# A gated graph network on one core: block products, copies and sums in another order

## The diff under test

The order of the seven block products on TensorE becomes A11, S1, S2, A12, S3, A22, S4, with the state's own products in groups of 4, 2 and 6 in place of 4, 4 and 4. ScalarE copies the chain ahead of the casts of the new state; the squares are cast and their rests taken in another order; VectorE transposes ahead of the square sums, and takes the last nodes' rest inside the state update of the next unit. The update gate and the last 12 matmuls of the candidate run with the output half outermost. Three of the 8 block copies go from ScalarE to VectorE, and the other five are spread anew. In the first unit the preparation of w3, w4 and w5 and the sums of the adjacency quarters change places. The hunk left out declares the semaphore `hn_placed`; blank lines are cut.

```diff
--- before.py
+++ after.py
...
@@ -201,6 +202,7 @@
         LAST = UNITS * PAIRS - 1
         COPIED = [(q, (q + step) % Q) for step in (0, 2) for q in range(Q)]
+        PLACED = 3
         SENT = [(q, (q + step) % Q) for step in (1, 3) for q in range(Q)]
         LAST_SENT, LAST_COPIED = SENT[:len(SENT) // 2], COPIED[:len(COPIED) // 2]
         LAST_MOVED = SENT[len(SENT) // 2:] + COPIED[len(COPIED) // 2:]
@@ -431,10 +433,13 @@
                 block_product(u, chain, A11, H11, 1)
                 block_product(u, pair_sum, S1, T1, 2)
-                block_product(u, alone, A12, H21, 1)
                 pe.wait_ge(snap_ready, snaps_before(u) + 1)
                 block_product(u, chain, S2, T2, 2, joins=True)
+                block_product(u, alone, A12, H21, 1)
+
+                pe.wait_ge(snap_ready, snaps_before(u) + 2)
+                block_product(u, chain, S3, T3, 3, joins=True)
                 pe.wait_ge(ht_head_ready, 2 * u + 2)
                 pe.wait_ge(ht_rest_ready, 2 * u + 2)
@@ -442,16 +447,13 @@
                 pe.wait_ge(r_ready, 2 * u)
                 state_products(parity, 0, 4)
-                pe.wait_ge(snap_ready, snaps_before(u) + 2)
-                block_product(u, chain, S3, T3, 3, joins=True)
-                state_products(parity, 4, 8)
-
                 pe.wait_ge(snap_ready, snaps_before(u) + 3)
                 block_product(u, chain, A22, T4, 3, joins=True)
-
-                pe.wait_ge(square_summed, snaps_before(u) + 2)
+                state_products(parity, 4, 6)
+
+                pe.wait_ge(square_summed, snaps_before(u) + 1)
                 block_product(u, pair_sum, S4, H22, 4, joins=True)
-                state_products(parity, 8, 12)
+                state_products(parity, 6, 12)
             def state_products(parity, start, stop):
@@ -469,14 +471,14 @@
             def update_gate(u):
-                for k in range(K):
-
-                    pe.wait_ge(a_head_ready, 4 * u + 3 + k)
-                    pe.wait_ge(a_rest_ready, 4 * u + 3 + k)
-                    for o in range(K):
+                for o in range(K):
+                    for k in range(K):
+                        if o == 0:
+
+                            pe.wait_ge(a_head_ready, 4 * u + 2 * k + 2)
+                            pe.wait_ge(a_rest_ready, 4 * u + 2 * k + 2)
                         last = weigh("w3", ps_r, a_head, a_rest, k, o, last=k == K - 1, joins=True)
-                        if k == K - 1:
-                            last.then_inc(z_done, 1)
+                    last.then_inc(z_done, 1)
             def reset_gate(u):
@@ -554,14 +556,14 @@
                 if setup:
                     pe.wait_ge(w_head_ready, 5)
                     pe.wait_ge(w_rest_ready, 5)
-                for k in range(K):
-
-                    pe.wait_ge(rh_head_ready, 2 * u + k + 1)
-                    pe.wait_ge(rh_rest_ready, 2 * u + k + 1)
-                    for o in range(K):
+                for o in range(K):
+                    for k in range(K):
+                        if o == 0:
+
+                            pe.wait_ge(rh_head_ready, 2 * u + k + 1)
+                            pe.wait_ge(rh_rest_ready, 2 * u + k + 1)
                         last = weigh("u5", ps_v, rh_head, rh_rest, k, o, last=k == K - 1)
-                        if k == K - 1:
-                            last.then_inc(v_done, 1)
+                    last.then_inc(v_done, 1)
@@ -650,6 +652,7 @@
                 else:
                     act.wait_ge(hn_sent, 16 * len(SENT) * u)
                     act.wait_ge(hn_copied, u)
+                    act.wait_ge(hn_placed, u)
             def first_nodes_head(whole):
                 nc.scalar.copy(rows_of(hn_head, slice(H11, H21 + 1)), node_rows(whole, 0, slice(0, C))
@@ -689,7 +692,7 @@
                 pair = i if k_unit == 0 else i + 1
                 final = last_pair and k_unit == UNITS - 1
-                copied = LAST_COPIED if final else COPIED
+                copied = LAST_COPIED if final else COPIED[PLACED:]
                 if not very_first:
                     candidate(u)
                 if isinstance(u, int) and u < PLAIN:
@@ -698,43 +701,38 @@
                         for k in range(K):
                             state_head(u, other, k)
                     aggregation_head(u, 1)
-                    if not very_first:
-                        copy_blocks(u, copied, 0, 7)
-                        for part in range(2):
-                            sums_head(part)
+                    if very_first:
+                        for w in ("w3", "w4", "w5"):
+                            weight_head(w)
+                    else:
+                        copy_blocks(u, copied, 0, 3)
                 else:
                     snap(u, 0, 1)
+                    snap(u, 1, 3)
                     if not ended:
                         state_head(u, other, 0)
-                    snap(u, 1, 4)
+                    elif following:
+                        split_x_t(pair, other)
+                    snap(u, 2, 5)
                     if not ended:
                         state_head(u, other, 1)
-                    elif following:
-                        split_x_t(pair, other)
-                    square_head(u, 0, 0, 1)
-                    snap(u, 2, 5)
-                    copy_blocks(u, copied, 0, 1)
-                    square_head(u, 1, 1, 2)
-                    copy_blocks(u, copied, 1, 1)
                     chain_head(u, 0, 1)
-                    copy_blocks(u, copied, 2, 2)
+                    square_head(u, 0, 0, 2)
+                    square_head(u, 1, 1, 1)
                     square_head(u, 1, 0, 3)
-                    if not final:
-                        copy_blocks(u, copied, 4, 3)
+                    copy_blocks(u, copied, 0, 3)
                 for o in range(K):
                     gate(u, o)
-                    if very_first and o == 0:
-                        weight_head("w4")
-                    elif o == 0 and not very_first and not final:
-                        copy_blocks(u, copied, 7, 1)
+                    if final and o == 0:
+                        copy_blocks(u, copied, 3, 1)
+                    elif not very_first and not final:
+                        copy_blocks(u, copied, 3 + o, 1)
                 for o in range(K):
                     act.wait_ge(r_done, 2 * u + o + 1)
                     nc.scalar.activation(r[:, o, :], ps_r[:, o, :], ACT.Sigmoid, bias=bias[:, 1, o:o + 1]
                                          ).then_inc(r_ready, 1)
-                    if very_first and o == 0:
-                        weight_head("w5")
-                    elif o == 0 and not final:
+                    if o == 0 and not very_first and not final:
                         whole = rows(pair, other) if ended else moved_rows
                         nodes_landed(u, pair, other, ended)
                         first_nodes_head(whole)
@@ -746,6 +744,8 @@
                     weight_head("u5")
                     split_x_t(pair, other)
+                    for part in range(2):
+                        sums_head(part)
                 elif not final:
                     sums_of_nodes_head(u, slice(T1, T2 + 1, T2 - T1), slice(0, 2), 2)
                     sums_of_nodes_head(u, slice(T3, T4 + 1), slice(2, 4), 3)
@@ -761,7 +761,6 @@
                                ).then_inc(adj_head_ready, 1)
             split_x_t(0, 0)
             weight_head("u3")
-            weight_head("w3")
             act.wait_ge(bias_ready, 3)
             for k_unit in range(UNITS):
@@ -896,7 +895,15 @@
                     dve.wait_ge(hn_sent, 16 * (len(SENT) * (LAST - 1) + len(LAST_SENT)))
                 else:
                     dve.wait_ge(hn_sent, 16 * len(SENT) * u)
+                    dve.wait_ge(hn_placed, u)
                 dve.wait_ge(hn_copied, u)
+
+            def place_blocks(u):
+
+                dve.wait_ge(blocks_ready, u)
+                for q, j in COPIED[:PLACED]:
+                    last = nc.vector.tensor_copy(*block_move(q, j))
+                last.then_inc(hn_placed, 1)
             def adjacency_rest(c):
                 dve.wait_ge(adj_head_ready, c + 1)
@@ -937,10 +944,12 @@
                 dve.wait_ge(v_times_z, 2 * u - 1 + o)
                 nc.vector.tensor_tensor(ht[:, parity, o, :], v[:, o, :], h[:, o, :], ALU.add).then_inc(h_ready, 1)
-            def new_state(u, h, parity):
+            def new_state(u, h, parity, whole=None):
                 less_state(u, 0, h)
                 times_z(u, 0)
+                if whole is not None:
+                    last_nodes_rest(u - 1, whole)
                 less_state(u, 1, h)
                 plus_state(u, 0, h, parity)
                 times_z(u, 1)
@@ -1081,20 +1090,26 @@
                 final = last_pair and k_unit == UNITS - 1
                 if not very_first:
-                    new_state(u, h_before, other)
```

(32 more changed lines are left out.)

## What the kernel has to compute

```python
for _ in range(T):                       # T = 3
    a_in = jnp.einsum('nm,bmd->bnd', in_mat, h)
    a_out = jnp.einsum('nm,bmd->bnd', out_mat, h)
    av = jnp.concatenate([a_in, a_out], axis=-1)
    z = jax.nn.sigmoid(_lin(av, w3_w, w3_b) + _lin(h, u3_w, u3_b))
    r = jax.nn.sigmoid(_lin(av, w4_w, w4_b) + _lin(h, u3_w, u3_b))
    hv = jnp.tanh(_lin(av, w5_w, w5_b) + _lin(r * h, u5_w, u5_b))
    h = (1.0 - z) * h + z * hv
...
x = _layernorm(x + _L0_gnn_ref(x, adj, adj, ...), axis=-1)
```

## Where the time went without the edit

| what | value |
|---|---|
| median of 3 runs | 963.8 us (963.11 to 965.1) |
| the profiled execution: its time, its span | 962.81 us, 961.0 us |
| PE matmul, busy | 931.6 us (97%) |
| PE weight load, busy | 777.0 us (81%) |
| DVE, busy | 790.9 us (82%) |
| ACT, busy | 663.3 us (69%) |
| block copies on ACT, L672 | 372 copies, 150.3 us, 404 ns each |
| PE waits for `w_rest` from DVE in the first unit | 1.4 us and 0.8 us |
| granted TensorE clock | 0.997 |

### Profiler output for the unedited kernel

How to read it: one execution, slowest core, us unless ns; L and a number is a source line. 1 busy time by engine, 2 the same in 40 slices (tenths; PEclk the granted TensorE clock), 3 DMA queues, 4 the chain that set the end, 5 groups by cost and what they waited for, 6 DMA issues and landing times.

```text
span 961.0 us, 15602 instructions
## 1 busy us (share of the span) xinstructions
PE 931.6 (97%) x4901; PEld 777.0 (81%) x4901; DVE 790.9 (82%) x1553; ACT 663.3 (69%) x1361; POOL 41.1 (4%) x45
## 2 busy tenths in 40 slices
PE   7899999999999999999999999999999999999995
PEld 5688878888888888888888888788888888878884
DVE  5888778887888878888888888888887888788888
ACT  4676776677767776677767776677767776777662
POOL 0000000020000000000000000000000000000013
PEclk9999999999999999999999999999999999999998
DMA  5110001111011110111101201022010210100101
GB/s 218 56 55 12 19 16 56 55 38 40 12 55 55 44 33 11 55 61 37 33 11 59 83 11 33 11 65 77 11 33 18 94 41 11 38 18 12 34 15 69
DMA packets 28428, 40.89 MB, mean 43 GB/s; under 512 B 7024, under 2 KB 18928, under 8 KB 28400
## 3 DMA queue, kind: packets, MB, share of 16 engines
q1 hardware_dynamic: 28400, 40.53, 13.4%
HBM read 19.93 MB, written 8.39 MB: 29 GB/s over the span
## 4 chain that ended last, share of the span: by engine, by line
PE 81%; DVE 8%; ACT 7%; issue 3%; DMA 1%; POOL 0%; SPq 0%; DVEq 0%
PE ps_r L461 11%; PE ps_r L377 9%; PE ps_v L379 8%; PE ps_v L378 8%; PE ps_v L377 8%; PE ps_r L379 8%; PE ps_r L378 8%; PE ps_agg L416 6%; PE ps_agg L422 5%; PE ps_agg L418 5%; ACT z L679 3%; ACT v L606 2%; DVE v L933 2%; DVE v L927 1%; DVE ht L938 1%
## 5 line engine op out<-in xcount | busy, mean ns | idle before, releaser
L672 ACT COPY hn<-h_blocks 32x256 f32<-32x256 f32 x372 | 150.3, 404 | 22.8 <-DVE h_blocks L953 16.7
L377 PE MATMUL ps_r<-a_head,w_head 128*128 128x512 f32 x384 | 156.6, 408 | 8.8 <-ACT z L679 1.9
L416 PE MATMUL ps_agg<-adj_head,hn_head 128*128 128x256 f32 x552 | 148.4, 291 | 6.7 <-ACT rh L618 6.7
L378 PE MATMUL ps_r<-a_rest,w_head 128*128 128x512 f32 x384 | 150.1, 391 | 0.0
L379 PE MATMUL ps_r<-a_head,w_rest 128*128 128x512 f32 x384 | 149.9, 390 | 0.0
L418 PE MATMUL ps_agg<-adj_rest,hn_head 128*128 128x256 f32 x552 | 143.9, 282 | 0.0
L416 PEld LDWEIGHTS ps_agg<-adj_head,hn_head 128*128 128x128 f32 x552 | 104.5, 189 | 28.4 <-issue 13.1
L422 PE MATMUL ps_agg<-adj_head,hn_rest 128*128 128x256 f32 x552 | 111.0, 283 | 0.0
L377 PEld LDWEIGHTS ps_r<-a_head,w_head 128*128 128x128 f32 x384 | 71.9, 187 | 48.0 <-ACT z L679 26.3
L606 ACT ACTIVATE v<-ps_v,bias 128x512 f32<-128x512 f32 x94 | 64.4, 690 | 63.9 <-PE ps_v L379 63.9
L418 PEld LDWEIGHTS ps_agg<-adj_rest,hn_head 128*128 128x128 f32 x552 | 105.0, 190 | 2.5
(11 more groups left out here) (130 smaller groups left out, 2049.4 us busy)
## 6 DMA issues: line engine op xcount, KB each, us to landing
hn<-h_blocks SPq DMA_DIRECT2D x372, 32.0 KB, 1.9
x_all<-in_x SPq DMA_DIRECT2D x16, 512.0 KB, 3.3
xt<-in_x_t SPq DMA_DIRECT2D x16, 512.0 KB, 4.3
out<-x_all SPq DMA_DIRECT2D x15, 512.0 KB, 2.7
x_all<-in_w_t SPq DMA_DIRECT2D x3, 512.0 KB, 8.3
x_all<-in_adj_t SPq DMA_DIRECT2D x4, 256.0 KB, 5.4
x_all<-in_u_t SPq DMA_DIRECT2D x2, 256.0 KB, 7.8
out<-x_all SPq DMA_DIRECT2D x2, 256.0 KB, 2.3
```

The source lines that it names most:

```text
L377: nc.tensor.matmul(acc, lhs_head, rhs_head, start=first, stop=False, skip_group_check=joins)
L378: nc.tensor.matmul(acc, lhs_head, rhs_rest, start=False, stop=False, skip_group_check=joins)
L416: nc.tensor.matmul(acc, hn_head[:, h, c, :], adj_head[:, a, c, :], start=c == 0 and not joins, stop=False, skip_group_check=joins)
L672: last = nc.scalar.copy(*block_move(q, j))
```

## Forecast, written ahead of the run

TensorE, busy for 97% of the span, was taken as the bound. Removing 17, 17 and about 2 us (36), less 8 and 1 to 2 given back, nets about 26 us: 938 us, 8 in 10 between 929 and 952.

## On the chip

Change in run time: -1.5%.

The changed kernel takes 949.59 us (median of 4 runs, 948.39 to 951.02) against 963.79 us before: 14.2 us less, ratio 0.9852, 95% interval 0.9833 to 0.987. The profiled execution is the slowest of the four, so its span shrank by 11.8 us only, from 961.0 to 949.2 us.

A forecast was written before the change was run, and what follows sets the result against it.

The forecast's parts named there:

- both mechanisms of the gain: Two TensorE waits removed: 17 us at the reset gate (47 x 0.36) and 17 us at ScalarE's chain copy.
- what is given back: Costs set against the gain: 8 us of TensorE waits at the last product, 1 to 2 us for VectorE's block copies.
- The forecast's price for these units: TensorE, units without a residual ahead: 0.36 us removed at the reset gate and 0.22 us at the chain copy.
- The failed term: Last block product, roughly 14 units following a residual: TensorE waits some 0.6 us for VectorE's sum, 8 us given back.
- The price of the copies on VectorE: Three block copies add about 1.1 us of VectorE work per unit; 1 to 2 us in all given back.
- The start: Start of the program: w4 and w5 are prepared earlier, about 2 us removed.
- The other side: VectorE, near 88% busy, late in every unit, holding TensorE over 0.8 us a unit: 968 us; slower given 0.08.

## Afterwards

### Why the prediction was right, and where it was too hopeful

The forecast was 938 us within 929 to 952; 949.6 was measured. The direction and both mechanisms of the gain held, and what is given back was mis-sized.

**What made the kernel faster.** TensorE sets the time, and it got rid of two pauses in nearly every unit: the one for ScalarE's copy of the chain, which used to stand behind the cast of the new state, and the one ahead of the reset gate for the first sigmoid, which could start only after 9 of 12 matmuls. In the changed kernel's trace the second is gone, and of the first, 0.12 us and 0.1 of refill (the time lost until matmuls stand at their usual distance again), 0.09 us are left. The 31 units without a residual ahead fell from 19.3 to 18.75 us each, 17.0 us in all. The forecast's price for these units, 0.12 + 0.26 us and 0.1 of refill at each pause, 0.58 us, was right to 0.03 us. Put back alone, the old gate order brings the kernel to 971.2 us, 21.6 above the changed one. That is the whole gain and more; 12.7 us of it are in the units without a residual ahead, 0.4 us each. The new place of ScalarE's copy was not put back alone: its share, the remaining 0.15 us a unit, is read from the traces.

**The gains are not a sum of parts.** The new gate order alone, in the kernel before, gives 970.3 us, 6.7 slower: it wants the last square's rest 0.69 us sooner, and there TensorE pauses for 0.40 to 0.48 us. With the rest of the change around it, the earlier squares and the six state matmuls behind the last product among it, it pays; which part makes the difference was not tried. The forecast treated the pauses as removed by the whole change, which was right, but did not say that the gate order by itself would lose.

**The failed term: what is given back at the last product.** The forecast took 0.6 us in some 14 units, 8 us. The trace shows 15.7 us of idle time there in 14 units, and the refills and slow stretches behind them come on top, from two causes:

- The residual addition stands ahead of the state update on VectorE and delays the transpose and the sum by about its 1.2 us. This cause was named in the forecast; its size is 1.07 us a unit (19.82 in place of 18.75), not 0.6. With the residual cut to one column unit 1 fell to 18.75 us. Over 14 units this is 15 us. So these units hardly gained: 19.9 to 20.0 us before, 19.8 after where no jump precedes.
- The jump back of VectorE's loop, which the forecast had not seen. The three block copies of each unit lengthened the loop's body on VectorE from 345 to 363 instructions, as the program is built; the instruction queue's packets rose from 13 to 37, and the first instruction of the next round starts 2.3 us after the last one of the old. Of this 1.1 us showed as idle time, TensorE waited 2.0 us in place of 0.7, and in two of five pairs it then ran at half rate, which cost 1.6 us more each time. With VectorE's loop unrolled, and nothing else changed, the kernel takes 941.6 us: the jumps cost 8.0 us of the 11.6 by which the forecast was too low. A body lengthened to 363 instructions by waits that are always met made the kernel before 2.4 us slower, with the same 26 packets in the stretch of the five jumps where it had none.

That 949.6 us still lies inside the range is in part luck: 8.0 us of it are a cost that no term of the forecast had.

The Trainium skill, "Runtime: NRT & Kernel Launch", section "Instruction fetch mechanics", says that a taken branch whose target lies outside the instruction memory's current two pages forces a fetch by DMA before execution goes on. The added packets, one of them 1.8 to 2.1 us ahead of VectorE's first instruction behind each of the five jumps, and the absence of the stall in straight code agree with it. The same section puts most engines' memory at 512 instructions. The body without a stall has 345 and the one with it 363, both fewer, so the body's length against that figure does not tell the two apart here. Where the body begins in VectorE's program differs between them too, by 14 or 15 instructions, and no run separates its place from its length.

**The price of the copies on VectorE.** The forecast set 1 to 2 us for them by their busy time. As work they cost nothing that the traces show: VectorE still waits 0.74 us behind them for the moved blocks. The 18 instructions that they add to the loop bring the stall, and with it the 8.0 us: with all copies on ScalarE the body has 345 instructions again, the queue 13 packets, and there is no stall. On ScalarE, in the one placing measured, all eight copies made 954.6 us, 13.0 above the unrolled kernel, which has no stall either, as they stood ahead of the squares' casts.

**The start.** 2 us were forecast for the earlier weights. The first two units shrank by 0.6 us in the trace of the changed kernel, where TensorE ran for 4 us at its lower clock level, and by 1.9 us in that of the unrolled one, which has the same instructions there and no such stretch. So the term held, and what the clock took back is not the change's.

**The other side.** VectorE late in every unit, 968 us, did not come: in units 2 to 5 TensorE has no repeated wait left. What came was VectorE late in the units behind a residual.

### What to carry to other kernels

Instructions moved to an engine that is busy but not critical can cost by their count rather than by their time: check that engine's instruction packets within the loop and what stands behind its jump back, and look for a unit that is long only in the rounds that a jump precedes. An order that takes away one wait by asking for another operand sooner pays only if that operand is early already; here the gate order alone was 6.7 us slower than neither, the rest of the change without it 7 us slower (the loop's stall included), and both together 14 us faster. After shortening the critical engine, price each operand that it now asks for sooner in the unit with the most work ahead of it, not in the typical one.

### What the hardware showed that was not expected

- A jump back of VectorE's loop is free with a body of 345 instructions (three kernels) and takes 1.7 to 2.6 us, from the start of the last instruction to that of the first, with 363 (four kernels). Between 215 and 820 us, over the five jumps, the instruction queue moves no packet in the first case and 25 or 26 in the second; straight code has 11 there and no stall. In all four kernels with the stall VectorE goes on about 2 us after a packet that falls near the jump (1.8 to 2.1 us, 20 jumps). Whether the body's length or its place in the program brings the stall was not separated. Long work as the loop's last instruction hides part of it: the residual's 1.2 us did.
- TensorE's granted clock was 0.53, near the lower level of 1.2 GHz, for the 3.6 us after an idle 1.95 us in one pair, and 1.00 after an idle 2.01 us in another of the same run (484.0 to 487.5 us). In a third the matmuls ran at full rate for 1.3 us before they slowed. The first block matmuls of the program slowed for 4 us in one profiled execution and not in another of the same instructions. Which pairs fell differed between kernels: two of five in the changed one, three with the short residual, three with the old gate order. What selects them was not tried.
- The first matmul of 256 columns after a pause stands 0.21 us ahead of the next in place of 0.12 (483.94 to 484.15 us), so each wait costs about 0.1 us more than its idle time lists.
